# A routed mixture of experts: the token lists of the later experts scattered to device memory instead of multiplied out on TensorE

## Chip, cores and metric

The kernel runs on one core of one Trainium2 chip. The metric is device time in microseconds (us), lower is better. TensorE (PE) does the matmuls, with its weight loads shown apart as PEld; VectorE is DVE, ScalarE is ACT, GpSimd is POOL, SyncE is SP. A trailing q (SPq) marks what an engine's sequencer does, such as issuing a DMA.

## What is computed

One gated block: cross-attention into a context, then a mixture of eight experts of which each token uses four. All is float32.

```python
x = x + tanh(g_xattn[0]) * xattn(layernorm(x), ctx_512, ...)      # 8 x 112 tokens, 512 wide
xn = layernorm(x).reshape(896, 512)
probs = softmax(xn @ router_w)                                    # 8 experts
gates = top 4 of probs, normalised to sum 1, zero elsewhere
h1 = silu(xn @ w1[e]); h2 = silu(h1 @ w2[e]); out_e = h2 @ w3[e]  # 512 -> 1024 -> 1024 -> 512
x = x + tanh(g_ffn[0]) * sum over e of gates[:, e] * out_e
```

## The kernel before

`build_attention` runs first and leaves the updated x in `acc`; the change does not touch it. `build_experts` follows, in two stages.

**Routing.** SP loads constants (L1029 to L1032, `iota` last), four weight units, and writes x to the output and zeros and the normalised rows `xn2` to the device-memory tables `out` and `xn_rows` (semaphore `rows_stored`). PE waits for all constants (`route_loaded`), turns each of the seven 128-token blocks and multiplies it with the router. DVE ranks the logits, makes `mask` and `gates`, and PE makes each token's position in each expert's list by matmuls against a triangle of ones. DVE then writes `pos_tab` and `row_tab`.

**A list.** An expert's list is 512 slots (CAP), in four blocks of 128; a slot holds a token number and a gate, or, when it is empty, a padding row and zero. Before, it is a product: for each of the seven token blocks DVE compares `iota` with the positions (`hot`, L1217, a 128x512 one-hot tile, three buffers), and PE multiplies the one-hot with four columns of `row_tab`. For list 0 that is one wide matmul a block (L1357) and four small turns; for each later list it is `lists_of`, four matmuls a block into `bank_t` (L1340), which stand in PE's order between the matmuls of the item before, after its groups m = 2 to 8. `make_list` (L1230 to L1237, at m = 9) turns the sums into row indices and gates.

**Items.** A hardware loop runs over the items: eight experts, plus one for each expert with more than 512 tokens (none here, so there are eight items). Each engine has its own copy of the loop. In an item PE does 16 groups m (m = 0 to 7 the first layer, twelve matmuls each; m = 8 to 15 the second, 24 each) and then four blocks of the third layer, 24 matmuls each. Every product is three passes over float32 split in a high and a low part (L34 to L36). An item is 448 or 512 tokens wide in the first two layers, by `by_width`. Weights come in 16 units of 512 KB an item through four buffers `raw`; ACT makes `w_hi`, DVE `w_lo`; SP loads unit u+4 when unit u is split (`unit_lo`). For each m ACT makes `h_full` and `h_hi` (waiting for the `h_lo` of two groups before), DVE `h_lo` (semaphore `h_ready`), and PE waits before group m for the `h_lo` of group m-3. POOL gathers the next item's rows by four indirect DMAs (L1072) once DVE has written `idx_next`, later adds this item's four result blocks to the output by indirect DMAs (L1081), waits for them to land and frees `y_sb` (`y_free`).

## Time and profile before

| | us |
|---|---|
| median of 3 runs (1387.06 to 1388.19) | 1387.68 |
| the profiled execution, its own time | 1383.28 |
| its span in the profile | 1381.2 |
| PE busy | 1278.1 (93% of the span) |
| DVE busy | 715.2 (52%) |
| ACT busy | 655.0 (47%) |
| POOL busy | 379.6 (27%) |

The stages read from the timeline: attention until 587.7 us, routing until PE's first expert matmul at 640.15 us, then the eight items until about 1381 us. A busy time of PE counts overlapping matmuls once, so an engine that is shown busy through a whole stretch has no idle gap there; how fast the stretch goes is read from the distance between the starts of its matmuls.

### The profile page before, as it was taken

The page shows a single profiled execution, that of the slowest core. Times are in us where ns is not written, and L with a number is a line of the kernel's source. Part 1 is how long each engine was busy: PE and PEld are TensorE (multiplying, and loading weights), DVE is VectorE, ACT ScalarE, POOL GpSimd, SP SyncE. Part 2 cuts the span into 40 slices and gives each one's busy share as a digit, 9 for nine tenths or more (in the row PEclk, how much of TensorE's full clock was granted, in tenths as well). Part 3 has the DMA queues.
Part 4 walks back from the last instruction along what each step waited for, and adds up shares of the span by engine and source line. Part 5 has one row for each costly group of instructions (what it writes and reads, how often), then busy time and mean ns, then how long its engine had stood idle before and what let it go on. Part 6 is the DMA issues. An engine that isn't in the chain of part 4 may idle for free.

```text
span 1381.2 us, 17823 instructions
## 1 busy us (share of the span) xinstructions
PE 1278.1 (93%) x5985; PEld 1064.1 (77%) x5986; DVE 715.2 (52%) x1265; ACT 655.0 (47%) x1245; POOL 379.6 (27%) x354
## 2 busy tenths in 40 slices
PE   5878989898989899966999999999999999999996
PEld 4667867787678667854878889989899888898885
DVE  4886748765876576555442344434434344343432
ACT  4566546645664566432343344444444444444432
POOL 2783347434642554231101100111001110111011
PEclk9898999999999999957999999999999999999998
DMA  5100001000100000063343343453534434444232
GB/s 187 54 27 28 1 27 54 28 1 28 54 28 0 28 14 1 0 241 107 114 138 70 121 137 76 136 122 121 153 76 134 119 97 133 95 137 129 84 121 46
DMA packets 44553, 112.74 MB, mean 82 GB/s; under 512 B 5988, under 2 KB 13022, under 8 KB 44504
## 3 DMA queue, kind: packets, MB, share of 16 engines
q1 hardware_dynamic: 36296, 93.76, 20.9%
q0 software_dynamic: 7488, 17.83, 6.7%
q8 instruction: 27, 0.44, 0.1%
q10 hardware_dynamic: 720, 0.53, 0.1%
q14 instruction: 22, 0.18, 0.0%
HBM read 97.94 MB, written 14.16 MB: 81 GB/s over the span
## 4 chain that ended last, share of the span: by engine, by line
PE 54%; DVE 1%; DMA 1%; issue 0%; POOL 0%; SPq 0%; ACT 0%; ACTq 0%; POOLq 0%; DVEq 0%
PE bank_h L34 13%; PE bank_h L36 12%; PE bank_h L35 12%; PE bank_y L34 4%; PE bank_y L35 4%; PE bank_y L36 4%; PE bank_t L1340 1%; PE bank_t L1350 1%; PE bank_t L1311 1%; PE bank_h L1318 0%; DMA iota<-in_iota 0%; DMA xg<-xn_rows,idx_next 0%; PE bank_t L1357 0%; SPq L1031 0%; PE bank_y L1350 0%
## 5 line engine op out<-in xcount | busy, mean ns | idle before, releaser
L1284 DVE TENSOR_TENSOR h_lo<-h_full,h_hi 128x512 fp32r<-128x512 f32 x128 | 88.6, 692 | 366.6 <-ACT h_hi L1132 366.6
L1131 ACT ACTIVATE h_full<-bank_h 128x512 f32<-128x512 f32 x128 | 76.6, 599 | 304.0 <-PE bank_h L36 304.0
L34 PE MATMUL bank_h<-h_hi,w_hi 128*128 128x512 f32 (+1 forms) x512 | 198.0, 387 | 0.0
L36 PE MATMUL bank_h<-h_hi,w_lo 128*128 128x512 f32 (+1 forms) x512 | 195.0, 381 | 0.0
L35 PE MATMUL bank_h<-h_lo,w_hi 128*128 128x512 f32 (+1 forms) x512 | 194.5, 380 | 0.0
L1212 DVE TENSOR_TENSOR w_lo<-raw,w_hi 128x1024 fp32r<-128x1024 f32 x128 | 155.3, 1224 | 30.6 <-ACT w_hi L1106 30.6
L1081 POOL DMA_INDIRECT out_x<-y_sb,idx x32 | 50.5, 1579 | 343.4 <-ACT y_sb L1144 343.4
L1106 ACT ACTIVATE w_hi<-raw 128x1024 fp32r<-128x1024 f32 x132 | 138.4, 1063 | 13.0 <-DMA raw<-in_units 13.0
L244 POOL TENSOR_TENSOR turned<-turned,sin_q 128x448 f32<-128x448 f32 x96 | 121.8, 1293 | 77.5 <-ACT turned L331 77.5
L278 POOL TENSOR_TENSOR probs<-probs,rinv 112x375 f32<-112x375 f32 x128 | 103.7, 813 | 140.6 <-DVE rinv L526 140.6
L1072 POOL DMA_INDIRECT xg<-xn_rows,idx_next x36 | 38.2, 1060 | 325.6 <-DVE idx_next L1236 317.4
L352 ACT ACTIVATE probs<-bank_b,nmax 112x375 f32<-112x375 f32 x128 | 73.5, 575 | 85.9 <-DVE nmax L522 85.9
L36 PEld LDWEIGHTS bank_h<-h_hi,w_lo 128*128 128x128 f32 x512 | 96.1, 188 | 16.9
L35 PEld LDWEIGHTS bank_h<-h_lo,w_hi 128*128 128x128 f32 x512 | 96.2, 188 | 15.3
L34 PEld LDWEIGHTS bank_h<-h_hi,w_hi 128*128 128x128 f32 x512 | 96.2, 188 | 15.0
L34 PE MATMUL bank_y<-w_hi,h_hi 128*128 128x512 f32 x256 | 103.4, 404 | 3.0 <-DVE w_lo L1212 3.0
L34 PE MATMUL bank_h<-xT_hi,w_hi 128*128 128x512 f32 (+1 forms) x256 | 101.9, 398 | 2.4 <-issue 2.4
L35 PE MATMUL bank_y<-w_lo,h_hi 128*128 128x512 f32 x256 | 101.5, 396 | 0.0
L36 PE MATMUL bank_y<-w_hi,h_lo 128*128 128x512 f32 x256 | 101.4, 396 | 0.0
L35 PE MATMUL bank_h<-xT_lo,w_hi 128*128 128x512 f32 (+1 forms) x256 | 98.0, 383 | 0.0
L36 PE MATMUL bank_h<-xT_hi,w_lo 128*128 128x512 f32 (+1 forms) x256 | 97.9, 382 | 0.0
L513 DVE TENSOR_TENSOR roped<-roped,turned 128x448 f32<-128x448 f32 x96 | 88.7, 960 | 0.0
(230 smaller groups left out, 2647.4 us busy)
## 6 DMA issues: line engine op xcount, KB each, us to landing
raw<-in_units SPq DMA_DIRECT2D x132, 512.0 KB, 3.5
wo<-in_wo SPq DMA_DIRECT2D x16, 256.0 KB, 2.8
wq_raw<-in_wq SPq DMA_DIRECT2D x15, 256.0 KB, 3.1
wc_raw<-in_wc SPq DMA_DIRECT2D x15, 192.0 KB, 3.3
out_x<-acc SPq DMA_DIRECT2D x1, 1792.0 KB, 12.1
xn_rows<-xn SPq DMA_DIRECT2D x1, 1792.0 KB, 12.7
acc<-in_x SPq DMA_DIRECT2D x3, 512.0 KB, 6.7
wqr<-in_wqr SPq DMA_DIRECT2D x16, 96.0 KB, 2.3
```

The source lines that it names most:

```text
L34: mm(out, lhs_hi, rhs_hi, start=first, stop=False)
L35: mm(out, lhs_hi, rhs_lo, start=False, stop=False)
L36: return mm(out, lhs_lo, rhs_hi, start=False, stop=last)
L244: pool.tensor_tensor(v, v, sin_q[:, i:i + 1, :].to_broadcast([P, B // 2, S]), ALU.mult).then_inc(sine_ready, 1)
L278: pool.tensor_tensor(probs[:, hh, :], probs[:, hh, :], rinv[:, hh:hh + 1].to_broadcast([S, L]), ALU.mult).then_inc(prob_ready, 1)
L352: nc.scalar.activation(probs[:, hh, :], score_bank(b, hh)[0:S, 0:L], ACT.Exp, bias=nmax[:, hh:hh + 1], accum_out=rowsum[:, hh:hh + 1]).the ...
L513: v.tensor_tensor(roped[:, c, i, :], roped[:, c, i, :], turned[:, c, i, :], ALU.add).then_inc(rope_ready, 1)
L1081: pool.indirect_dma_start(sum_rows, bass.IndirectOffsetOnAxis(ap=idx[:, i:i + 1], axis=0), y_sb[:, i, :], None, compute_op=ALU.add).then_i ...
L1106: nc.scalar.activation(w_hi[:, u % RING, :], raw[:, u % RAW, :], ACT.Copy).then_inc(unit_hi, 1)
L1131: nc.scalar.activation(h_full[:, m % 2, :], bank_h[m % 3][:, :], ACT.Silu)
L1212: v.tensor_tensor(w_lo[:, u % RING, :], raw[:, u % RAW, :], w_hi[:, u % RING, :].bitcast(F32), ALU.subtract).then_inc(unit_lo, 1)
L1284: v.tensor_tensor(h_lo[m // FK][:, m % FK, 0:CAP], h_full[:, m % 2, 0:CAP], h_hi[m // FK][:, m % FK, 0:CAP].bitcast(F32), ALU.subtract).th ...
```

## The change

Only list 0 is still a product. The lists of all later items are made by stores. At routing DVE works out for every token and item a destination row `dest` in a new device-memory table `list_rows` (1024 rows an expert, then spare rows to which tokens that don't use the expert go) and an `entry` of two numbers, token and gate. SP first fills the table with padding entries by one copy, `list_init`, which stands behind `iota` and ahead of the weight loads; three constants (`entry`, `spare`, `slot_base`; 896, 448 and 224 bytes a partition) are loaded ahead of `iota`. POOL scatters list w+1 by seven indirect DMAs of 128 rows of 8 bytes (`store_list`), the first right after the gather of item 0, the others after each item's gather. SP loads a list (512 rows of 8 bytes, one DMA) between the weight units 5 and 6 of an item, waiting for the stores to land; DVE copies it to indices and gates at m = 8 (`next_list`). DVE also waits at m = 0 of each item until the stores of `dest_cur` and `entry_cur` have landed, before it fills them again (`pick_entries`). The one-hot tiles and `lists_of` leave the item loop, and the tables that the extra items needed leave routing.

```diff
@@ -860,6 +860,7 @@
 AHEAD = 4
 RING = 8
 ROWS = TOK + CAP
+LIST = 2 * CAP
...
+        list_rows = nc.dram_tensor("list_rows", [E * LIST + NIT * TOK, 2], F32, kind="Internal").ap()
...
-        pos_tab = sb("pos_tab", [P, NIT, NT])
-        row_tab = sb("row_tab", [P, NIT, NT, 4], F32R)
+        pos_tab = sb("pos_tab", [P, NT])
+        row_tab = sb("row_tab", [P, NT, 4], F32R)
+        entry = sb("entry", [P, NIT, NT, 2])
+        entry_cur = sb("entry_cur", [P, NT, 2])
+        dest = sb("dest", [P, NIT, NT], U32)
+        dest_cur = sb("dest_cur", [P, NT], U32)
+        loaded = sb("loaded", [P, BLK, 2])
+        bases = sb("bases", [1, NIT], mybir.dt.int32)
...
+                              (expert_id, "expert_id"), (pad_row, "pad_row"), (entry, "entry"), (spare, "spare"), (slot_base, "slot_base")):
                 sp.dma_start(dst[:], io[name]).then_inc(route_loaded, 16)
             sp.dma_start(iota[:], io["iota"].partition_broadcast(P)).then_inc(route_loaded, 16)
+            sp.dma_start(list_rows[0:E * LIST, :], io["list_init"]).then_inc(list_cleared, 16)
...
+                at = sp.value_load(bases[0:1, bass.ds(w + 1, 1)], min_val=0, max_val=(E - 1) * LIST + CAP)
                 for u in range(NU - AHEAD):
                     sp.wait_ge(unit_lo, NU * w + u + 1)
                     sp.sem_inc(load_begins, 1)
                     load(e, u + AHEAD)
+                    if u == 1:
+                        sp.wait_ge(list_stored, 16 * NT * w + 16 * NT)
+                        sp.wait_ge(idx_ready, w + 1)
+                        sp.sem_inc(load_begins, 1)
+                        sp.dma_start(loaded[:], list_rows[bass.ds(at, CAP), :].rearrange("(i p) c -> p i c", p=P)).then_inc(list_loaded, 16)
...
+            def store_list(n):
+                pool.wait_ge(entry_ready, n)
+                pool.sem_inc(scatter_begins, 1)
+                for t in range(NT):
+                    pool.indirect_dma_start(list_rows, bass.IndirectOffsetOnAxis(ap=dest_cur[:, t:t + 1], axis=0), entry_cur[:, t, :], None).then_inc(list_stored, 16)
             gather(0)
+            pool.wait_ge(list_cleared, 16)
+            store_list(1)
             items = items_count(pool)
             with pool.Fori(0, items) as w:
                 gather(w + 1)
+                store_list(w + 2)
...
-            dve.wait_ge(route_loaded, 16 * 8)
+            dve.wait_ge(route_loaded, 16 * 11)
...
-            then(v.tensor_scalar(posm[:], bank_t[0:P, NT * E:2 * NT * E].rearrange("s (b e) -> s b e", e=E), 1.0, None, ALU.add))
-            then(v.tensor_tensor(posm[:], posm[:], mask[:], ALU.mult))
+            pos = bank_t[0:P, NT * E:2 * NT * E].rearrange("s (b e) -> s b e", e=E)
+            v.scalar_tensor_tensor(out=pos_tab[:], in0=pos[:, :, 0], scalar=1.0, in1=mask[:, :, 0], op0=ALU.add, op1=ALU.mult)
+            v.tensor_copy(posm[:], pos)
             v.tensor_copy(count[:], bank_t[:, 2 * NT * E:2 * NT * E + E])
-            v.tensor_scalar(pos_tab[:, 0:E, :], posm[:].rearrange("s b e -> s e b"), -1.0, None, ALU.add)
-            gates_by_expert = gates[:].rearrange("s b e -> s e b")
-            then(v.tensor_copy(row_tab[:, 0:E, :, 2], gates_by_expert))
-            then(v.tensor_tensor(row_tab[:, 0:E, :, 3], gates_by_expert, row_tab[:, 0:E, :, 2].bitcast(F32), ALU.subtract))
+            then(v.tensor_copy(row_tab[:, :, 2], gates[:, :, 0]))
+            then(v.tensor_tensor(row_tab[:, :, 3], gates[:, :, 0], row_tab[:, :, 2].bitcast(F32), ALU.subtract))
             dve.sem_inc(tables_ready, 1)
...
-            def hot(n, b):
-                dve.wait_ge(hot_used, NT * n + b + 1)
-                v.tensor_scalar(onehot[:, b % HOT, :], iota[:], pos_tab[:, bass.ds(n, 1), b], None, ALU.is_equal).then_inc(hot_ready, 1)
+            def hot(b):
+                dve.wait_ge(hot_used, b + 1)
+                v.tensor_scalar(onehot[:, b % HOT, :], iota[:], pos_tab[:, b:b + 1], None, ALU.is_equal).then_inc(hot_ready, 1)

             def copy_list():

                 dve.wait_ge(hot_used, NT + HOT)
...
-            def make_list(n):
-                if isinstance(n, int):
-                    dve.wait_ge(list_turned, 1)
-                else:
-                    dve.wait_ge(hot_used, NT * n + NT + HOT)
+            def first_list():
+                dve.wait_ge(list_turned, 1)
                 v.tensor_copy(lists[:], bank_t[:, 0:BLK * 4].rearrange("p (i c) -> p i c", c=4)).then_inc(list_step, 1)
-                dve.wait_ge(list_step, 4 * n + 1)
+                dve.wait_ge(list_step, 1)
                 v.tensor_scalar(row_f[:], lists[:, :, 1], -1.0, 1.0, ALU.mult, ALU.add).then_inc(list_step, 1)
-                dve.wait_ge(list_step, 4 * n + 2)
+                dve.wait_ge(list_step, 2)
                 v.tensor_tensor(row_f[:], row_f[:], pad_row[:], ALU.mult).then_inc(list_step, 1)
-                dve.wait_ge(list_step, 4 * n + 3)
+                dve.wait_ge(list_step, 3)
                 v.tensor_tensor(idx_next[:], row_f[:], lists[:, :, 0], ALU.add).then_inc(idx_ready, 1)
-                v.tensor_tensor(gate_next[:], lists[:, :, 2], lists[:, :, 3], ALU.add).then_inc(list_step, 1)
+                v.tensor_tensor(gate_next[:], lists[:, :, 2], lists[:, :, 3], ALU.add).then_inc(gate_ready, 1)
+            def next_list(w):
+                dve.wait_ge(list_loaded, 16 * w + 16)
+                v.tensor_copy(gate_next[:], loaded[:, :, 1]).then_inc(gate_ready, 1)
+                v.tensor_copy(idx_next[:], loaded[:, :, 0]).then_inc(idx_ready, 1)
+            def pick_entries(n):
+                v.tensor_copy(dest_cur[:], dest[:, bass.ds(n, 1), :].rearrange("s o b -> s (o b)"))
+                v.tensor_copy(entry_cur[:], entry[:, bass.ds(n, 1), :, :].rearrange("s o b c -> s (o b) c")).then_inc(entry_ready, 1)
...
-                hot(0, b)
+                hot(b)
             copy_list()
-            make_list(0)
+            first_list()
+            by_expert = "s b e -> s e b"
+            then(v.tensor_tensor(slot[:], posm[:].rearrange(by_expert), slot_base[:], ALU.add))
+            v.tensor_copy(entry[:, 0:E, :, 1], gates[:].rearrange(by_expert))
+            then(v.tensor_tensor(slot[:], slot[:], mask[:].rearrange(by_expert), ALU.mult))
+            then(v.tensor_tensor(dest[:, 0:E, :], slot[:], spare[:, 0:E, :], ALU.add))
+            v.tensor_copy(dest[:, E, :], dest[:, 0, :])
+            v.tensor_copy(entry[:, E, :, 1], gates[:, :, 0])
+            v.tensor_copy(dest_cur[:], dest[:, 1, :])
+            v.tensor_copy(entry_cur[:], entry[:, 1, :, :]).then_inc(entry_ready, 1)
...
-            pick = sel[0:P].unsqueeze(1).to_broadcast([P, NT, E, E])
-            v.tensor_tensor(pair[:], pick, posm[:].unsqueeze(2).to_broadcast([P, NT, E, E]), ALU.mult)
-            then(v.tensor_tensor(pair2[:], pick, gates[:].unsqueeze(2).to_broadcast([P, NT, E, E]), ALU.mult))
...
-            then(v.tensor_reduce(rank[:], pair[:], AX_X, ALU.add))
...
-            then(v.tensor_reduce(gate_ovf[:].rearrange("s q b -> s b q"), pair2[:], AX_X, ALU.add))
-            then(v.tensor_copy(row_tab[:, E:2 * E, :, 2], gate_ovf[:]))
-            v.tensor_tensor(row_tab[:, E:2 * E, :, 3], gate_ovf[:], row_tab[:, E:2 * E, :, 2].bitcast(F32), ALU.subtract)
...
+            then(v.tensor_scalar(bases_f[:], items_f[:], float(LIST), None, ALU.mult))
+            then(v.tensor_scalar(bases_f[:, E:2 * E], bases_f[:, E:2 * E], float(CAP), None, ALU.add))
+            v.tensor_copy(bases[:], bases_f[0:1, :])
+            v.tensor_scalar(n_items[:], n_ovf[0:1, :], float(E), None, ALU.add)
+            then(v.tensor_copy(experts[:], items_f[0:1, :]))
...
+                    if m == 0:
+                        dve.wait_ge(list_stored, 16 * NT * w + 16 * NT)
+                        pick_entries(w + 2)
                     if m == FK // 2:
                         dve.wait_ge(y_free, w + 1)
-                        dve.wait_ge(list_step, 4 * w + 4)
+                        dve.wait_ge(gate_ready, w + 1)
                         v.tensor_copy(idx[:], idx_next[:])
                         v.tensor_copy(gate[:], gate_next[:]).then_inc(cur_ready, 1)
-                    if m < NT:
-                        hot(w + 1, m)
-                    if m == NT + LAG:
+                    if m == FK:
                         dve.wait_ge(cur_ready, w + 1)
-                        make_list(w + 1)
+                        next_list(w)
...
-            def lists_of(n, b):
-                pe.wait_ge(hot_ready, NT * n + b + 1)
-                for i in range(BLK):
-                    last = mm(bank_t[:, 4 * i:4 * i + 4], onehot[:, b % HOT, i * P:(i + 1) * P],
-                              row_tab[:, bass.ds(n, 1), b, :].rearrange("s o c -> s (o c)"),
-                              start=(b == 0 and i == 0), stop=(b == NT - 1), skip_group_check=True)
-                last.then_inc(hot_used, 1)
...
-                        if LAG <= m < NT + LAG:
-                            lists_of(w + 1, m - LAG)
```

`posm` now holds the bare positions and `iota` counts from 1. The rest of the item table (`ovf_pair`, `ovf_at`, `sel`) stays in kind.

## Rows read from the trace of the kernel before

**Rows 1.** The page: span, busy time of PE, and the chain that ended last by engine.
```profile
span 1381.2 us, 17823 instructions
PE 54%; DVE 1%; DMA 1%; issue 0%; POOL 0%; SPq 0%; ACT 0%; ACTq 0%; POOLq 0%; DVEq 0%
```
**Rows 2.** Busy time by stretch; columns: stretch, length, PE, PEld, DVE, ACT, POOL, clock, DMA share, GB/s.
```profile
640.15:734.60 94.45, 91.45 (x408) 74.15 (x409) 36.59 (x50) 36.55 (x55) 7.23 (x6) 0.98 0.38 117
829.00:915.60 86.60, 86.60 (x430) 76.95 (x429) 36.39 (x50) 38.68 (x58) 10.87 (x8) 1.00 0.43 121
1088.50:1183.00 94.50, 94.50 (x430) 76.81 (x429) 36.50 (x50) 38.50 (x58) 10.29 (x8) 1.00 0.39 111
```
**Rows 3.** Timeline of PE around a list product, 448 wide: start, duration, line.
```profile
846.93 0.37 PE L36 MATMUL bank_h<-xT_hi,w_lo 128*128 128x448 f32 x1
847.14 0.50 PE L1340 MATMUL bank_t<-row_tab,onehot 128*128 x4
...
848.00 0.37 PE L36 MATMUL bank_h<-xT_hi,w_lo 128*128 128x448 f32 x1
...
848.61 0.37 PE L36 MATMUL bank_h<-xT_hi,w_lo 128*128 128x448 f32 x1
```
**Rows 4.** The same, 512 wide, item 0.
```profile
653.05 0.39 PE L36 MATMUL bank_h<-xT_hi,w_lo 128*128 128x512 f32 x1
...
654.20 0.39 PE L36 MATMUL bank_h<-xT_hi,w_lo 128*128 128x512 f32 x1
...
654.90 0.39 PE L36 MATMUL bank_h<-xT_hi,w_lo 128*128 128x512 f32 x1
```
**Rows 5.** Groups of instructions by line: count, then busy us and mean ns.
```profile
L1340 PE MATMUL bank_t<-row_tab,onehot 128*128 x224 | 28.0, 230 | 0.0
```
**Rows 6.** Timeline at the start of routing: the issue of constants, and PE's first matmul.
```profile
590.43 0.43 SPq L1031 DMA_DIRECT2D pad_row<-in_pad_row  x1
590.91 0.43 SPq L1032 DMA_DIRECT2D iota<-in_iota  x1
595.89 1.97 PE L1318 MATMUL bank_h<-ident,xn 128*128 128x128 f32 x8 [9.21 <-DMA iota<-in_iota]
```
**Rows 7.** DMA in the window 587.7 to 591.0 us.
```profile
DMA packets 724, 0.18 MB, mean 56 GB/s; under 512 B 468, under 2 KB 724, under 8 KB 724
q1 hardware_dynamic: 724, 0.18, 26.0%
```
**Rows 8.** DMA in the window 600 to 622 us, busy tenths in 40 slices.
```profile
DMA  9999999999999999999999998310000000000000
```
**Rows 9.** Timeline of DVE from the positions to the first one-hot.
```profile
620.85 0.22 DVE L1201 TENSOR_SCALAR posm<-bank_t 128x56 f32<-128x56 f32 x1 [1.16 <-PE bank_t L1331]
622.28 3.02 DVE L1217 TENSOR_SCALAR onehot<-iota,pos_tab 128x512 fp32r<-128x512 f32 x7 [0.23 <-DVE row_tab L1207]
```
**Rows 10.** POOL's gathers and scatters: timeline of item 0 and of item 1.
```profile
632.98 0.96 POOL L1072 DMA_INDIRECT xg<-xn_rows,idx_next  x1 [0.30 <-issue]
781.14 1.03 POOL L1072 DMA_INDIRECT xg<-xn_rows,idx_next  x1 [38.47 <-DVE idx_next L1236]
819.78 1.62 POOL L1081 DMA_INDIRECT out_x<-y_sb,idx  x1 [33.76 <-ACT y_sb L1144]
```
**Rows 11.** The gathers, then the scatters, of the whole run: issue to landing.
```profile
DMA to landing us min/median/max: 3.4/3.7/5.6
DMA to landing us min/median/max: 4.5/4.8/7.0
```
**Rows 12.** Timeline of item 0: DVE's first h_lo, ACT's weight unit 6, SP's first weight loads.
```profile
645.75 0.69 DVE L1284 TENSOR_TENSOR h_lo<-h_full,h_hi 128x512 fp32r<-128x512 f32 x1 [6.69 <-ACT h_hi L1132]
660.95 1.06 ACT L1106 ACTIVATE w_hi<-raw 128x1024 fp32r<-128x1024 f32 x1
635.35 87.37 SPq L1027 DMA_DIRECT2D raw<-in_units  x20
```
**Rows 13.** Waits from 735 us on: who waited for whom, total, times, longest.
```profile
ACT w_hi L1106 <- DMA raw<-in_units: 11.1, 7, 1.6
```

49 lines of the change are left out of this document (29 added, 20 removed).

## The prediction

> **What bounds the kernel now.** I read the page first: a span of 1381.2 us, and a chain that ended last in which PE has 54% of the span and no other engine more than 1% [rows 1]. Then the busy time by stretch, one stretch an item. In the items after the first PE is busy through the whole stretch, 86.60 of 86.60 us in a 448-wide item and 94.50 of 94.50 in a 512-wide one, while DVE, ACT and POOL stand at 36 to 39 and 11 us and the DMA engines at some 0.4 of their time [rows 2]. So in the item loop, 741 of 1381 us, time goes away only when PE has less to do, and an added wait costs something only if it gets through to PE. Only item 0 has a hole in PE, 3.0 us (94.45 less 91.45), which lies at its third layer and which nothing here touches. Last I read the routing stage instruction by instruction, since there each engine waits in turn and a microsecond added to the chain is one added to the time.
>
> **Removed: the list products on PE.** The timeline shows what one token block costs between two groups of matmuls. In a 448-wide item the last matmul ahead of the product starts at 846.93 and the third one behind it, the same pass of the next step, at 848.00, which is 1.07 us; the next such step, with no product in it, goes from 848.00 to 848.61, 0.61 us. The product cost 0.46 us [rows 3]. In a 512-wide item it is 654.20 - 653.05 = 1.15 us against 654.90 - 654.20 = 0.70, so 0.45 [rows 4]. I take 0.45, with 0.44 to 0.46 as bounds for the rounding. There are 224 such matmuls in fours [rows 5], 56 products, seven in each of eight items: 56 x 0.45 = **-25.2 us** (24.6 to 25.8). The rows give PE no idle time there, neither before nor behind the product, so nothing else stands to fill what is taken out. What could: PE must not start group m before the `h_lo` of group m-3. ACT takes two activations for a group, DVE one subtraction and at times a weight split; both are busy for less than half of each item [rows 2], so a group of twelve matmuls that comes 0.45 us sooner doesn't outrun them.
>
> **Removed from DVE:** seven 128x512 comparisons and the list arithmetic of each item. DVE isn't the bound, so 0.
>
> **Added ahead of `iota`.** PE's first routing matmul starts at 595.89, after 9.21 us of idle time that the landing of `iota` ended; `iota` was issued at 590.91, one issue slot of 0.48 us behind `pad_row` [rows 6]. Three more constants go ahead of it: 3 x 0.48 = **+1.4 us**, all on the chain, as PE works through its seven blocks without a pause afterwards. Their bytes (about 196 KB) add to the same queue. The DMA engines were only 26% busy up to 591 us with packets of this kind [rows 7], so I take nothing for the bytes; the upper bound is that they move no faster than this window's 56 GB/s, 196 / 56 = 3.5 us in place of 1.4. So 1.4 to 3.5.
>
> **Added behind `iota`:** the copy that fills `list_rows`, 64 KB, and with it everything that SP issues later in routing comes some 2 us later. The cover is this: the engines are full until about 613.8 us and idle from about 615.4 us on (the 40 slices are 0.55 us each) [rows 8], and the first one-hot, which needs all those stores, starts at 622.28 [rows 9]. That is a reserve of 6.9 us. Cost 0; beyond the reserve each microsecond would count.
>
> **Changed on DVE in routing.** Between the positions (620.85) and the first one-hot (622.28) lie 1.43 us [rows 9]: six small instructions, in a chain with waits. After the change the positions become `pos_tab` in one instruction, and one step with its wait (an instruction of 0.22 us and the gap behind it) and one unwaited instruction drop out, and the two table writes are an eighth as wide: **-0.4 us** (0.2 to 0.6). Behind list 0, DVE's table work is about as long as before (the wide products for extra items go, the `dest` chain comes); it ends while the gather of item 0 is still landing, so 0 either way.
>
> **Added: POOL's stores, and two waits on them.** An indirect DMA occupies POOL for 0.96 us (gather) to 1.62 us (accumulating scatter) plus 0.30 us to the next, and lands 3.7 us (gather) or 4.8 us (scatter, at most 7.0) after its issue [rows 10, 11]. A plain scatter of eight-byte rows isn't in the trace; I bound it by these two. Seven cost 8.8 to 13.4 us of POOL. In items 1 and later they follow the gather, which itself comes one group sooner. In item 1 the gather began at 781.14 and the first result scatter at 819.78 [rows 10], 38.6 us apart; gather and stores need 14 to 19. DVE's wait for them is at the next item, SP's too. Hidden, cost 0; POOL would be late only if a store took over 4.8 us, which is (38.6 - 5.0) / 7.
>
> Item 0 is the tight place. The last gather starts at 632.98 [rows 10]; with the +1.0 us of the routing stage the stores start near 635.3, the last one is issued at 642.9 to 646.8, and lands 3.7 to 7.0 us later: 647 to 654 us. DVE waits for them at m = 0, where it is at 646.4 + 1.0 [rows 12]. Behind it on DVE are the `h_lo` of group 1 and weight unit 4; ACT waits for that `h_lo` at group 3 and PE at group 4. The last matmul of group 3 starts at 653.05 before [rows 4]; 0.23 us on, less the one product that stands ahead of it, plus 1.0, group 4 will start at 653.8. DVE needs 1.0 us after the landing. So the cost is 0 up to a landing at 652.8 and at most 1.2 us for one at 654. As a plain scatter needs no read of its target in the DMA's arithmetic, it is nearer to the gather: **0**.
> SP waits at the same point, with the loads of weight units 6 and 7 behind it. They were issued in one go from 635.35; unit 6 is first used by ACT at 660.95 [rows 12]. Issued at 648 to 655 and landed 4 to 5 us later, they still come in time, barely at the late end. Later lists are landed long before SP asks. The load of a list is 512 packets; at 26% of 16 engines over 3.3 us for 724 packets, 19 ns each [rows 7], that is 0.6 us of the engines, ahead of a weight load. ACT already waits 11.1 us for weights in seven waits [rows 13] that never reach PE. Cost 0.
>
> **A rule that speaks against the change.** The Trainium skill, DMA: Bandwidth & Descriptors, Specifications, says that below 512 bytes a DMA engine reads, modifies and writes its target. All list stores are of 8 bytes. By that rule a store would be nearer to the accumulating scatter than to the gather, and the item-0 wait would be 1.2 us and not 0; no row here shows a small write to device memory.
>
> **Sum.** -25.2 + 1.4 - 0.4 = -24.2 us. The profiled execution took 1383.28 us, so it would take 1359.1. The median of the runs shown stands 4.4 us above it, at 1387.68; I expect the same offset: 1363.5 us, 1.7% faster. The likeliest case has its own range from 1387.68 - 25.8 + 0.8 less 1 for the spread of runs, 1361.7, to 1387.68 - 24.6 + 3.3 + 1.2 = 1367.6.
>
> **Rivals.**
> *A, the stores of list 1 land late.* Place: DVE's wait at m = 0 of item 0 and SP's beside it. For it: the seven stores begin only when the gather is done, 10 us ahead of the wait, and eight-byte writes are unpriced. Against: later items have 30 us and more of room. Beyond 652.8 us every microsecond is PE's. A landing at 655 to 665 costs 2 to 12 us: 1366 to 1376.
> *B, the two list copies move in eight-byte packets and hold up SP's queue.* This is the one that can end slower. The fill of the table is 8192 rows of 8 bytes; both sides are one contiguous run, so I expect few large packets: the constants `router` and `before` would alone be 1536 packets if they went by their innermost rows of 32 bytes, and the window counts 724 for all loads in it [rows 7]. If it goes row by row, at 19 ns it is 8192 x 0.019 / 16 = 9.7 us, 2.8 over the reserve of 6.9: 1366. A packet between two memories may cost more. At p ns it costs 0.512 p - 6.9 us; it eats the whole gain at p = 61 and makes the kernel slower by over 0.2% from 66: 1390 or more.
> *C, the gain is smaller because something else fills the gaps,* such as PE waiting for ACT and DVE at group starts. For it: ACT, DVE and PE hand over three groups deep only. Against: their load of less than half [rows 2]. If a third to a half were lost: 1372 to 1376.
> *D, POOL is late in every item,* stores above 4.8 us each. Each microsecond over costs 7 an item: at 5.5 us a store 5 us an item, 8 items, and some 1403. Against: more than three times the scatter's time.
>
> **Chances.** Likeliest case 0.72; A 0.11; B 0.07, of which 0.03 slower, 0.01 near even and 0.03 little lost; C 0.07; D 0.03, of which 0.02 slower. A measurement here can tell a change of about 0.2%, 2.8 us, from none. Faster by more: 0.72 + 0.11 + 0.03 + 0.07 = 0.93; within: 0.02; slower: 0.05. The range, 1361 to 1372 us, holds the likeliest case, the cheap ends of A and B, and leaves out the far ends of both, half of C, and D, some 0.17 together.
>
> **What will show it.** Line L1340 gone and each item's stretch shorter by 3.2 us, 83.4 and 91.3, with PE still busy throughout: the main term. `iota` landing about 1.4 us later and the first expert matmul at about 641.2: the front. The seven stores' mean time on POOL and their landing, and in item 0 the time of DVE's second `h_lo` against PE's group 4: A. The packet count under 512 bytes, higher by some 12,000 (9 x 7 stores of 128 rows and 8 loads of 512) and not by 20,000: B. The prediction is wrong if PE shows idle time at group starts in items 1 to 7, or if the first one-hot waits for the stores of rows.

## The result, and the profile after

The changed kernel takes 1345.6 us (median of 4 runs, 1344.9 to 1350.43), the one before 1387.37 us beside it (4 runs, 1386.71 to 1388.19). The ratio is 0.9706, with a 95% interval of 0.9682 to 0.973: 2.9% faster. The forecast was 1363.5 us, 1.7% faster, with a range of 1361 to 1372. The direction was right; the gain was 41.8 us where 24.2 were forecast, and the time lies below the range.

The profiled executions took 1383.28 us before and 1344.91 after. Their spans, 1381.2 and 1343.1 us, differ by 38.1 us, and it is this difference that the rows can explain. Of the 3.7 us between this and the 41.8, 3.4 are the place of the profiled executions among the runs (the one before stood 4.1 us under its median, the one after 0.7) and 0.3 lie around the span.

The page after, against [rows 1]: span, chain by engine, and the packet count of all DMA.

```profile
span 1343.1 us, 17262 instructions
PE 53%; DVE 1%; DMA 1%; issue 0%; POOL 0%; SPq 0%; ACT 0%; POOLq 0%; DVEq 0%; ACTq 0%
DMA packets 51260, 113.16 MB, mean 84 GB/s; under 512 B 12548, under 2 KB 19710, under 8 KB 51208
```

PE is still what bounds the kernel. Now the busy time by stretch, against [rows 2], same columns. The stretches here run from the first matmul of an item to that of the next: item 0 (512 wide), item 1 (512), item 2 (448), item 5 (512).

```profile
639.56:735.80 96.24, 93.70 (x400) 76.23 (x401) 33.63 (x42) 36.65 (x55) 18.56 (x17) 0.96 0.52 127
735.80:825.90 90.10, 90.10 (x401) 73.72 (x400) 33.37 (x42) 38.53 (x57) 18.11 (x15) 1.00 0.49 116
825.90:907.70 81.80, 81.80 (x401) 73.63 (x400) 33.44 (x42) 38.52 (x57) 18.77 (x15) 1.00 0.57 129
1071.30:1161.40 90.10, 90.10 (x402) 73.72 (x401) 33.38 (x42) 38.53 (x57) 18.09 (x15) 1.00 0.46 117
```

From item 1 on PE has no idle time in either kernel, and the clock is at its upper level in both. The matmul records of an item fell from 430 to 401 or 402: the 28 product matmuls are gone. But the stretches are 81.80 and 90.10 us, not the 83.4 and 91.3 that the prediction gave. With PE busy throughout in both, the rest must be in how fast it works. The timeline of PE shows it; these are successive starts of the same pass of one step, 448 wide in item 2 and 512 wide in item 1.

```profile
840.13 0.36 PE L36 MATMUL bank_h<-xT_hi,w_lo 128*128 128x448 f32 x1
840.73 0.36 PE L36 MATMUL bank_h<-xT_hi,w_lo 128*128 128x448 f32 x1
841.33 0.36 PE L36 MATMUL bank_h<-xT_hi,w_lo 128*128 128x448 f32 x1
...
738.34 0.39 PE L36 MATMUL bank_h<-xT_hi,w_lo 128*128 128x512 f32 x1
739.02 0.39 PE L36 MATMUL bank_h<-xT_hi,w_lo 128*128 128x512 f32 x1
739.71 0.39 PE L36 MATMUL bank_h<-xT_hi,w_lo 128*128 128x512 f32 x1
```

Three matmuls take 0.60 us where they took 0.61 to 0.62 ([rows 3]: 848.00 to 848.61), and 0.685 where they took 0.70 [rows 4]. Nothing in the diff touches these matmuls. Over the whole run the medians for three matmuls are 0.616 and 0.700 us before, 0.600 and 0.687 after.

The front, against [rows 6] and [rows 9]: `iota` (L1047), the fill of the table (L1048), the first weight loads (L1042), PE's first routing matmul, the positions, the first one-hot.

```profile
592.35 0.43 SPq L1047 DMA_DIRECT2D iota<-in_iota  x1
592.82 0.60 SPq L1048 DMA_DIRECT2D list_rows<-in_list_init  x1
593.46 2.00 SPq L1042 DMA_DIRECT2D raw<-in_units  x4
...
595.54 1.97 PE L1360 MATMUL bank_h<-ident,xn 128*128 128x128 f32 x8 [8.84 <-DMA iota<-in_iota]
...
620.50 0.17 DVE L1234 SCALAR_TENSOR_TENSOR pos_tab<-bank_t,mask 128x7 f32<-128x7 f32 x1 [1.17 <-PE bank_t L1373]
621.38 3.02 DVE L1248 TENSOR_SCALAR onehot<-iota,pos_tab 128x512 fp32r<-128x512 f32 x7 [0.23 <-DVE row_tab L1238]
```

`iota` is issued 1.44 us later than before and PE starts 0.35 us earlier. The list stores, which rival A was about: POOL's first and last store of list 1, DVE's first `h_lo`, its passage of the wait at m = 0 and its next `h_lo`, SP's load of the list, and PE's group 4.

```profile
633.52 0.99 POOL L1101 DMA_INDIRECT list_rows<-entry_cur,dest_cur  x1 [0.30 <-issue]
641.18 0.97 POOL L1101 DMA_INDIRECT list_rows<-entry_cur,dest_cur  x1 [0.30 <-issue]
...
645.44 0.69 DVE L1325 TENSOR_TENSOR h_lo<-h_full,h_hi 128x512 fp32r<-128x512 f32 x1 [6.93 <-ACT h_hi L1164]
646.54 0.17 DVE L1275 COPY dest_cur<-dest 128x7 uint32 x1 [0.40 <-DMA list_rows<-entry_cur,dest_cur]
646.67 0.17 DVE L1276 COPY entry_cur<-entry 128x14 f32 x1
648.19 0.69 DVE L1325 TENSOR_TENSOR h_lo<-h_full,h_hi 128x512 fp32r<-128x512 f32 x1 [1.34 <-ACT h_hi L1164]
...
646.61 0.38 SPq L1069 DMA_DIRECT2D loaded<-list_rows  x1
...
652.36 0.39 PE L34 MATMUL bank_h<-xT_hi,w_hi 128*128 128x512 f32 x1
```

DVE waits 0.40 us for the stores, and its next `h_lo` still waits for ACT. The last line is the first matmul of PE's group 4, which starts with no idle time before it. The 63 stores of the run by duration (ns, min/median/max), and from issue to landing:

```profile
L1101 POOL DMA_INDIRECT list_rows<-entry_cur,dest_cur x63: 954/977/1975, 633.5 to 1288.8; - x63
DMA to landing us min/median/max: 3.4/6.6/11.2
```

Two places show a change that the prediction has no line for. In item 0 PE has a hole ahead of its third layer in both kernels, 3.0 us before and 2.5 after; behind it the granted clock falls in the profile of the changed kernel and not in that of before. The same 6 us, first after, then before (the clock is the third number from the end):

```profile
710.00:716.00 6.00, 5.12 (x15) 4.07 (x16) 5.23 (x5) 3.72 (x5) 0.00 (x0) 0.72 0.49 122
710.00:716.00 6.00, 3.00 (x16) 2.22 (x15) 2.48 (x4) 3.41 (x6) 0.00 (x0) 1.00 0.28 90
```

And at the end, the closing DRAIN on POOL, first before, then after:

```profile
L869 POOLq DRAIN  x1: 5617/5617/5617, 1375.4 to 1375.4; - x1
L870 POOLq DRAIN  x1: 3088/3088/3088, 1339.8 to 1339.8; - x1
```

**The 38.1 us by stretch.** An item is taken from its first matmul to that of the next.

| stretch | before | after | difference |
|---|---|---|---|
| start to first expert matmul | 640.15 | 639.56 | -0.6 |
| item 0 | 99.28 | 96.24 | -3.0 |
| items 1 and 5 (512 wide) | 94.49, 94.53 | 90.11, 90.11 | -8.8 |
| items 2, 3, 4, 6 (448 wide) | 86.44 to 86.49 | 81.79 | -18.7 |
| item 7, to its last matmul | 94.29 | 89.87 | -4.4 |
| last matmul to the end | 12.6 | 10.1 | -2.5 |

These add up to -38.0. An item loses 4.4 to 4.7 us; the products explain 3.1 of it. The experiments are about the other 1.3 to 1.6, and after that about the stores, the front and the end.

### The profile page after: what moved, and what is told of

Its sections match the earlier page's. It is cut to its first block, busy times and chain, and to the rows that moved or that the text cites. A ratio compares the mean times of both kernels' runs of the same rounds, so it can differ in the third digit from the quotient of the medians.

```text
span 1343.1 us, 17262 instructions
## 1 busy us (share of the span) xinstructions
PE 1243.9 (93%) x5761; PEld 1040.5 (77%) x5762; DVE 689.6 (51%) x1204; ACT 654.9 (49%) x1245; POOL 449.3 (33%) x417
## 4 chain that ended last, share of the span: by engine, by line
PE 53%; DVE 1%; DMA 1%; issue 0%; POOL 0%; SPq 0%; ACT 0%; POOLq 0%; DVEq 0%; ACTq 0%
PE bank_h L34 12%; PE bank_h L36 12%; PE bank_h L35 12%; PE bank_y L34 5%; PE bank_y L36 4%; PE bank_y L35 4%; PE bank_t L1383 1%; PE bank_t L1353 1%; PE bank_h L1360 0%; SPq L1046 0%; DMA xg<-xn_rows,idx_next 0%; PE bank_t L1390 0%; DMA iota<-in_iota 0%; POOL xg L1094 0%; POOL out_x L1113 0%
## 5 line engine op out<-in xcount | busy, mean ns | idle before, releaser
L34 PE MATMUL bank_h<-h_hi,w_hi 128*128 128x512 f32 (+1 forms) x512 | 193.4, 378 | 0.0
L34 PE MATMUL bank_h<-xT_hi,w_hi 128*128 128x512 f32 (+1 forms) x256 | 97.2, 380 | 2.4 <-issue 2.4
```

Source lines behind the costliest of these rows:

```text
L34: mm(out, lhs_hi, rhs_hi, start=first, stop=False)
```

## Experiments

Each was timed beside the kernel before, on the chip that it ran on. Where one figure is given for a time, the kernel ran once. Such a time tells little by itself; the lengths of the items are firmer, as in most kernels those of one width differ by less than 0.2 us from item 1 on, and where they don't it is said.

### Products or placement

The smaller `pos_tab` and `row_tab` and the new small tiles together move everything that is allocated behind them: `xT_hi` goes from byte 132352 of a partition to byte 131808, 544 lower, with `xT_lo`, the `h` tiles and `y_sb`; the weight tiles in front stay. So the theory was that the spacing of the matmuls hangs on where their operands lie, and the rival that the change works some other way (less traffic on DVE, other waits, the loop's code).

**b_pad32** is the kernel before with 32 unused bytes a partition.

```diff
+        shift = sb("shift_pad", [P, 8])
         routing = ExitStack()
```

> The kernel before, with an unused tile of 32 bytes a partition allocated behind the list tables, so that all tiles behind it (the one-hots, xg, xT, h_full, h1, h2, y_sb) lie 32 bytes higher; the matmul operands xT and h then start at 32 modulo 64 as in the changed kernel, where before they start at 0. Theory placement: three passes of the first two layers take 0.600 us (448 wide) and 0.687 (512 wide) in place of 0.615 and 0.701, and the time falls by 9 to 13 us. Rival, the one-hots and products slow their neighbours: this kernel still has them, so 0.615 and 0.701 stay and the time is that of before within 1 us. Third: placement matters, but not modulo 64: no change here, a change in the run with the exact placement.

Measured: 1383.87 us (10 runs, 1382.38 to 1385.77) against 1385.44, ratio 0.999 (0.998 to 1.0001). The two medians can't be told apart. In the profile a 448-wide item takes 85.93 us and a 512-wide one 94.19, 0.5 and 0.3 less than before, so the spacing moves a little with 32 bytes that nothing uses, but not down to 0.600: neither of the first two expectations, but near the third.

**b_moved** keeps the whole work of before, products included, and puts the tiles behind the tables at exactly the addresses of the changed kernel.

```diff
-        row_tab = sb("row_tab", [P, NIT, NT, 4], F32R)
+        shift = sb("shift_pad", [P, 312])
...
         y_sb = sb("y_sb", [P, BLK, D])
+        row_tab = sb("row_tab", [P, NIT, NT, 4], F32R)
```

> The kernel before, with row_tab allocated last and a filler in its place, so that every tile from the one-hots to y_sb lies at the very address that it has in the changed kernel (544 bytes lower). All list products and one-hots remain. Theory placement: time falls by 9 to 13 us, to some 1375 to 1378; what is left to the changed kernel, 28 to 31 us, is the list products and routing. Rival, products and one-hots slow their neighbours: no change, 1387.

Measured: 1376.88 us (4 runs, 1375.31 to 1377.96), ratio 0.9937 (0.9912 to 0.9961). The items take 85.0 and 93.5 us, 1.5 and 1.0 less than before. Item 2, then a timeline of PE in it, the same pass of successive steps, a product between the first two:

```profile
835.54:920.55 85.01, 85.01 (x430) 76.73 (x429) 36.41 (x50) 38.52 (x57) 10.74 (x8) 1.00 0.44 123
...
842.55 0.36 PE L36 MATMUL bank_h<-xT_hi,w_lo 128*128 128x448 f32 x1
843.61 0.37 PE L36 MATMUL bank_h<-xT_hi,w_lo 128*128 128x448 f32 x1
844.21 0.36 PE L36 MATMUL bank_h<-xT_hi,w_lo 128*128 128x448 f32 x1
```

0.60 from step to step, and 1.06 with a product between: the spacing of the changed kernel with the product's 0.46 still there.

**a_pad544** is the changed kernel with 544 unused bytes, which put the operands back where they were before.

```diff
+        shift = sb("shift_pad", [P, 136])
         routing = ExitStack()
```

> The changed kernel with an unused tile of 544 bytes a partition, so that the one-hots to y_sb lie where they lay before. Theory placement: three passes go back to 0.615 and 0.701 us and the time is 9 to 13 us above the changed kernel's, some 1355 to 1359. Rival: no change, 1345.

Measured: 1357.84 us (4 runs, 1356.75 to 1358.58), ratio 0.9801 (0.9778 to 0.9825), profiled span 1355.5. Two steps of its timeline and the stretch of item 2:

```profile
840.19 0.37 PE L36 MATMUL bank_h<-xT_hi,w_lo 128*128 128x448 f32 x1
840.81 0.37 PE L36 MATMUL bank_h<-xT_hi,w_lo 128*128 128x448 f32 x1
```
```profile
829.00:912.35 83.35, 83.35 (x402) 73.71 (x401) 33.44 (x42) 38.52 (x57) 17.89 (x15) 1.00 0.54 127
```

Spacing as before, 0.616, and the items at 83.35 and 91.43 us: what the prediction gave for the change (83.4 and 91.3). The difference from before is 3.12 us a 448-wide item, 0.446 a product.

**a_products** is the changed kernel with seven groups of four product matmuls an item put back; their result goes unused.

```diff
                         last.then_inc(h_done, 1)
+                        if 2 <= m < NT + 2:
+                            for i in range(BLK):
+                                mm(bank_t[:, 4 * i:4 * i + 4], onehot[:, 0, i * P:(i + 1) * P], row_tab[:, m - 2, :],
+                                   start=(m == 2 and i == 0), stop=(m == NT + 1), skip_group_check=True)
```

> The changed kernel with 28 matmuls of the shape of the list products put back into PE's order in each item, at the same places, on fixed operands and with no wait; their result isn't used, and lists are still made by stores. By the prediction's main term, 56 x 0.45 = 25.2 us more than the changed kernel, some 1371, with the three-pass spacing unchanged at 0.600 and 0.687. Rival, that the products slowed the neighbouring matmuls through the whole item: 36 to 38 us more, and 0.615 and 0.701.

Measured: 1373.51 us (4 runs, 1372.63 to 1374.54), ratio 0.9912 (0.9888 to 0.9936). The items take 85.01 and 93.4 to 93.6 us, spacing 0.600 and 0.687: 3.2 to 3.5 over the changed kernel. Item 2:

```profile
835.69:920.70 85.01, 85.01 (x429) 76.74 (x428) 33.38 (x42) 38.51 (x57) 19.23 (x15) 1.00 0.54 124
```

The eight items together take 27 us more in the profile than in the changed kernel, where 25.2 were expected and 36 to 38 by the rival. With the two kernels themselves these fill a square: products or not, by old or new placement. In 448-wide items it reads 86.47, 85.0, 83.35, 81.79: the products are worth 3.1 to 3.2 us and the placement 1.5 to 1.6, whether or not the other is there. In 512-wide items it reads 94.5, 93.5, 91.43, 90.11: the products are worth 3.1 by the old placement and 3.3 to 3.5 by the new one, the placement 1.0 with products and 1.3 without, so there the two are not quite independent. Item 2 of b_moved and item 2 of a_products take the same 85.01 us with DVE busy for 36.41 and 33.38 us and POOL for 10.74 and 19.23, which leaves nothing to the rival of less traffic on DVE. That settles the item loop.

### What in the placement counts

Five more kernels move tiles of the changed kernel, each with an unused tile as in a_pad544. **a_pad32**, **a_pad128**, **a_pad192** and **a_pad512** put 32, 128, 192 and 512 bytes ahead of the routing tiles; **a_all32** puts 32 ahead of `raw`, so that weights and moving operands shift together.

```diff
+        shift_all = sb("shift_all", [P, 8])
         raw = sb("raw", [P, RAW, UNIT])
```

> The changed kernel with the tiles from the one-hots on 32 bytes higher, weights where they are. If the residue of the moving operand's address decides by itself (its start is now a multiple of 64), the item periods rise from 81.79 and 90.11 us to 83.35 and 91.43, as with 544 bytes. If it is a larger step that decides: periods within 0.1 us of the changed kernel's.

> The changed kernel with the weight tiles and everything behind them 32 bytes higher, so that the distance of weights and moving operands is that of the changed kernel. If the distance of the two decides (they are read at the same time): periods 81.79 and 90.11 us. If the place of the moving operand decides by itself: as the run with the 32 bytes behind the weights, whatever that gives.

> The changed kernel with the tiles from the one-hots on 512 bytes higher, 32 bytes below their place in the kernel before. If only the place within 512 bytes or less decides: periods 81.79 and 90.11 us. If the absolute place or a larger step does: near 83.35 and 91.43.

> The changed kernel with the tiles from the one-hots on 128 bytes higher; the distance of the moving operands from the weight tiles is then 192 modulo 256 (64 in the changed kernel, 96 in the kernel before, 128 in the one with 32 bytes added to it). If only the distance modulo 64 counts: periods 81.79 and 90.11 us. If a larger step counts too: another value, possibly better than the changed kernel's.

> The same with 192 bytes, distance 0 modulo 256. If only the distance modulo 64 counts: periods 81.79 and 90.11 us. If weights and moving rows that start at the same residue get in each other's way: periods above these, up to 83.35 and 91.43 or worse.

Measured, with the others of this kind. Addresses are bytes in a partition, from the program's allocation; the last columns are medians of three matmuls, layers 1 and 2, and the usual time of an item, in us.

```
kernel                  w_hi    xT_hi   difference  three matmuls   item
                                        mod 256     448    512      448    512
before                  47776   132352   96         .616   .700     86.47  94.5   with products
b_pad32                 47776   132384  128         .611+  .695+    85.93  94.2   with products
b_moved                 47776   131808   64         .600   .687+    85.0   93.5   with products
a_pad544                47776   132352   96         .616   .700     83.35  91.43
a_pad32                 47776   131840   96         .616   .700     83.35  91.43
changed kernel          47776   131808   64         .600   .687     81.79  90.11
a_all32                 47808   131840   64         .600   .687*    81.78  90.09 or 91.26
a_pad512                47776   132320   64         .600   .687*    81.79  90.11 or 91.26
a_pad128                47776   131936  192         .607   .700     82.0   90.94
a_pad192                47776   132000    0         .608   .680     82.0   88.93
(+: a mixture, up to .015 to either side; *: .687 in the items of 90.1 us, .700 in those of 91.26)
```

The times were 1357.51, 1347.21, 1347.84, 1348.18 and 1343.01 us, in the order of the headings above. a_pad32 and a_all32 have `xT_hi` at the same byte, 131840, and differ by 1.57 us in a 448-wide item: the place of the moving operand does not decide by itself. The changed kernel and a_all32 share the distance between the weight tiles and the moving operand and agree within 0.02 us, which points to that distance. Differences of 96 are slow wherever they occur, 64 is fast in a 448-wide item, and 0 is the fastest in a 512-wide one. That isn't the whole rule. Two kernels with a difference of 64, a_pad512 and a_all32, have 512-wide items of two lengths within one execution. Items 1 and 5 of a_all32:

```profile
736.84:828.10 91.26, 91.26 (x402) 74.02 (x400) 33.39 (x42) 38.56 (x57) 18.42 (x15) 1.00 0.49 115
1073.44:1163.53 90.09, 90.09 (x402) 73.72 (x401) 33.37 (x42) 38.53 (x57) 18.09 (x15) 1.00 0.47 117
```

The tiles lie at the same addresses in both items, so in 512-wide items something besides the placement counts, and it is worth nearly as much as the 1.32 us put down to placement there. No 512-wide item from item 1 on took 91.26 us in the profiles of the changed kernel, after and a_again; a_pad32 and a_pad544 took 91.43 in all of theirs. The runs don't show what sets it.

The Trainium skill, TensorE: Matmul & The Clock Gate, Step-by-step: what each phase is for, says that the array has two independent read ports into SBUF, and that a load of the next weights takes no bandwidth from a running matmul. By that rule one would expect no placement to matter for these two reads. These runs don't say which accesses collide, nor whether they are PE's reads or the writes of other engines to the same tiles, only that 32 bytes of relative distance are worth 1.6 us in 82.

### The stores of list 1 made late

**a_stores_late** lets POOL fill an unused part of `y_sb` 24 times before the stores of list 1, which holds them back by some 16 us (12.6 had been expected).

```diff
             pool.wait_ge(list_cleared, 16)
+            for n in range(24):
+                pool.memset(y_sb[:, BLK - 1, :], 0.0).then_inc(late, 1)
+                pool.wait_ge(late, n + 1)
             store_list(1)
```

> The changed kernel with some 12.6 us of memsets on POOL between the gather of item 0 and the first list's stores. Rival A of the prediction as a dose: landing near 646.5 + 13 = 659.5 us. By the prediction's slack (landing up to about 652 free, then one for one through the second h_lo and PE's group 4) item 0 is 7 us longer, 103 in place of 96.2, and all later items unchanged. The other theory, that the hand-over three groups deep hides it: under 2 us.

Measured: 1356.52 us. Item 0 takes 106.21 us, 9.97 more than in the changed kernel, and the later items are unchanged. The timeline around the wait (last store, DVE behind it, the matmul of group 4), then three stretches with the clock as third number from the end: the start of item 0 in the changed kernel, the same here, and group 4 here.

```profile
656.95 0.97 POOL L1102 DMA_INDIRECT list_rows<-entry_cur,dest_cur  x1 [0.30 <-issue]
661.00 0.17 DVE L1279 COPY dest_cur<-dest 128x7 uint32 x1 [12.88 <-DMA list_rows<-entry_cur,dest_cur]
662.11 0.76 PE L34 MATMUL bank_h<-xT_hi,w_hi 128*128 128x512 f32 x1 [7.21 <-DVE h_lo L1329]
```
```profile
639.56:643.20 3.64, 3.64 (x9) 2.86 (x10) 0.00 (x0) 0.00 (x0) 1.99 (x3) 0.50 0.60 226
640.79:646.90 6.11, 6.11 (x14) 4.79 (x15) 0.00 (x0) 0.58 (x2) 5.48 (x12) 0.50 0.00 1
662.11:667.36 5.25, 5.25 (x12) 4.09 (x13) 3.33 (x4) 1.98 (x3) 0.00 (x0) 0.50 0.79 256
```

The chain is the one of the prediction: DVE's `h_lo` of group 1 is queued behind the wait, ACT and PE behind it, and PE starts group 4 1.1 us after the landing (1.0 had been taken). PE idles 7.21 us for 12.88 us of DVE's wait, so the first 5.7 us of the wait are covered; the landing from which PE would wait comes out at 661.0 - 7.2 = 653.8. That is 13.0 us after this run's first expert matmul at 640.79. The prediction had 652.8 - 641.15 = 11.65, and the changed kernel itself gives 652.36 - 1.1 - 639.56 = 11.7; the rest is the slower start of item 0 in this run.

The 9.97 us are not the hole alone. From the starts of the matmuls: +1.1 ahead of the hole, because the clock stayed at its lower level (0.50, 1.2 GHz) for 6.1 us from the start of the item and not for 3.6; +7.4 for the hole; +2.5 in group 4, which took 5.25 us at a clock of 0.50 where it took 2.75 in the changed kernel; +0.5 from there to the third layer; and -1.5 in the third layer, ahead of which the clock did not fall this time. So the hole cost its own length and 2.5 us of lower clock behind it, 9.9 us. The first and the last term go by the execution, and the matmuls of group 4 start 1.28 us apart by threes, not 0.69.

### The weights put ahead of the table's fill

**a_init_late** issues the fill of `list_rows` behind the first four weight loads.

```diff
-            sp.dma_start(list_rows[0:E * LIST, :], io["list_init"]).then_inc(list_cleared, 16)
             for u in range(AHEAD):
                 load(0, u)
+            sp.dma_start(list_rows[0:E * LIST, :], io["list_init"]).then_inc(list_cleared, 16)
```

> The changed kernel with the copy that fills the list table issued behind the four weight loads instead of ahead of them. The weight loads then follow iota at once, as in the kernel before. If it was this copy that kept their packets off iota's, iota takes near 4.9 us to land again and PE's first routing matmul comes 1.0 to 1.4 us later, 9.2 us after the first constant's issue (7.8 in the changed kernel). If the landing is set by something else: 7.8 to 8.4 again.

Measured: 1350.36 us. Its attention stage ended 2.4 us later than in the changed kernel's profile, which has nothing to do with the edit, so times are counted from the issue of `router` (587.71 in the changed kernel, 590.14 here). The timeline, and `iota`'s landing:

```profile
594.78 0.43 SPq L1047 DMA_DIRECT2D iota<-in_iota  x1
595.25 2.12 SPq L1042 DMA_DIRECT2D raw<-in_units  x4
599.78 1.97 PE L1360 MATMUL bank_h<-ident,xn 128*128 128x128 f32 x8 [10.64 <-DMA iota<-in_iota]
```
```profile
DMA to landing us min/median/max: 5.0/5.0/5.0
```

`iota` is issued at 4.64 in both. It lands 5.0 us after its issue here and 3.1 in the changed kernel (4.9 before, where the weight loads also follow at once), PE starts at 9.64 against 7.83, and the first expert matmul is at 53.64 against 51.86. So with the weight loads right behind it `iota` lands later, and the 0.6 us issue of the fill between them covers it. How much that is worth is not the same each time: in the six profiles where the weight loads follow at once (all variants of the kernel before, and this one) `iota` landed 4.9 to 5.1 us after its issue, in the eleven with the fill between 3.1 to 4.2, and in those PE started at 7.83 to 8.91. The profile of the changed kernel is at the good end; another execution of it (a_again) had 3.7 and 8.39. The cover is worth 0.7 to 2.0 us, not 1.8 in every execution.

### What sets POOL's closing DRAIN

**b_more_dmas** is the kernel before with 63 more gathers at its end, one after the other, as many indirect DMAs as the change adds. They lengthen the run; only the DRAIN behind them is of interest.

```diff
                 pool.wait_ge(scattered, 16 * BLK * (w + 1))
                 pool.sem_inc(y_free, 1)
+            for n in range(63):
+                pool.indirect_dma_start(spare_rows[:], None, xn_rows, bass.IndirectOffsetOnAxis(ap=idx_next[:, 0:1], axis=0)).then_inc(more, 16)
+                pool.wait_ge(more, 16 * (n + 1))
```

> The kernel before, with 63 further gathers of 128 rows into an unused tile on POOL behind the item loop, each waited for, so that POOL has issued 131 indirect DMAs as in the changed kernel, not 68. Only POOL's closing drain is read from it; the time grows by 63 gathers. If the number of indirect DMAs sets the length of the drain: 3.09 us as in the changed kernel. If not: 5.62 us as before.

Measured: 1612.45 us, and

```profile
L869 POOLq DRAIN  x1: 5783/5783/5783, 1604.5 to 1604.5; - x1
```

The DRAIN keeps about the length of before, 0.17 us over it. It is 5.617 us in b_pad32, b_moved and b_pad160, and 3.088 in every variant of the changed kernel, a_products and a_pad544 among them. So neither the placement nor the products nor the count of indirect DMAs sets it. What does was not found.

### Placement alone on the kernel before, and a version that beats both

**b_pad160** is the kernel before with 160 unused bytes, which makes its difference 0 modulo 256; **a_pad192_r** is a_pad192 again and **a_again** the changed kernel again, timed side by side.

```diff
+        shift = sb("shift_pad", [P, 40])
         routing = ExitStack()
```

> The kernel before, product matmuls and all, with one unused tile of 160 bytes a partition ahead of the routing tiles: the distance from w_hi to xT_hi goes from 84576 (96 over a multiple of 256) to 84736 (a multiple of 256). Placement theory: matmul spacings as in a_pad192, .608 and .680 us where before has .616 and .700, so a 448-wide item takes 86.47 - 1.35 = 85.1 us and a 512-wide one 94.5 - 2.5 = 92.0; four of each make 15.4 us, and the time is about 1372 us. Rival, the placement acts only beside the other edits of the change: periods as before, 1387 us.

> The changed kernel with an unused tile of 192 bytes a partition, as in a_pad192, timed now. Placement theory: periods 82.0 and 88.9 us, some 1341 to 1345 us, that is about 3 us faster than the changed kernel in the same call (448-wide items +0.2, 512-wide items -1.2, four of each: -4). Rival, the single run of a_pad192 was within the spread: no difference between the two medians. The closing DRAIN of POOL stays near 3.1 us, as in every variant of the changed kernel.

> The changed kernel itself, beside the other two on the same chip: 1344 to 1351 us as measured already, periods 81.8 and 90.1 us, with some 512-wide items possibly at 91.3.

Measured, against 1385.59 us for the kernel before (9 runs): b_pad160 1376.48 (1374.93 to 1377.12), ratio 0.9935 (0.9915 to 0.9955); a_pad192_r 1343.61 (1339.68 to 1344.95), ratio 0.9698 (0.9681 to 0.9715); a_again 1347.24 (1346.2 to 1351.64), ratio 0.9729 (0.9708 to 0.9749). Item 1 of a_pad192_r, 512 wide, then items 1 (512) and 3 (448) of b_pad160:

```profile
733.22:822.15 88.93, 88.93 (x401) 73.70 (x400) 33.35 (x42) 38.52 (x57) 17.95 (x15) 1.00 0.49 119
```
```profile
740.17:832.64 92.47, 92.47 (x430) 76.83 (x428) 36.48 (x50) 38.52 (x57) 10.19 (x8) 1.00 0.38 113
918.62:1004.03 85.41, 85.41 (x429) 76.86 (x428) 36.40 (x50) 38.52 (x57) 10.81 (x8) 1.00 0.43 123
```

The highest of the five runs of a_pad192_r is below the lowest of a_again: 192 unused bytes make the changed kernel 3.6 us faster, as the items say (four 512-wide ones 1.2 us shorter, four 448-wide ones 0.2 longer: 4.0). On the kernel before, 160 unused bytes and no other edit give 9.1 us where 15.4 were expected. The 512-wide items gained 2.0 of the 2.5 expected; the 448-wide ones took 85.4 to 86.0 us, not 85.1, with three matmuls at 0.608 to 0.621, most often 0.620. So the sign carries over from one kernel to the other and the size only partly: the difference modulo 256 is not all that counts.

## Why the prediction was wrong, point by point

**The step that failed** is in "Removed: the list products on PE". After pricing the product it went on "so nothing else stands to fill what is taken out", asked only what could make the gain smaller, and let the rest of the item stand; the range took 24.6 to 25.8 us for the items on that footing. It looked for idle time and for waits. It took no account of the declarations in the diff: `pos_tab` and `row_tab` shrink, six new tiles come (`entry` to `bases`), and everything behind them moves by 544 bytes. In this kernel 96 groups of three matmuls an item, of layers 1 and 2, hang on that: 96 x 0.016 = 1.5 us in a 448-wide item and 96 x 0.013 = 1.2 in a 512-wide one, and measured 1.56 and 1.32. Over eight items that is 11.5 us, near half of the forecast gain again. b_moved and a_pad544 show it from both sides. The trace of before could not have priced it: it shows one placement only. It is the largest part of the miss and not the whole of it: a_pad544, where it is absent, still took 1357.84 us, 3 below the range, by the terms that follow.

**Where the 38.1 us went**, by cause: products -25.0 (56 x 0.446), placement -11.5, DRAIN -2.5, routing -0.6, clock in item 0 +1.4 (item 0 should have lost 3.1 + 1.3 = 4.4 and lost 3.0; its third layer, behind the hole, took 24.9 us where it took 23.4). The sum is -38.2. Against the forecast of -24.2 the profiled executions are off by 14 us: 11.5 of placement, 2.5 of DRAIN, 1.6 at the front, and 1.4 the other way. The other 3.7 us of the miss in the median are the offset of 4.4 us between profiled execution and median, taken over from before, which was 0.7 after.

**The products** were sized right: 0.45 forecast, 0.446 measured. Rival C, that other waits take the place of the products, fell: from item 1 on PE shows no idle time.

**Ahead of `iota`**, +1.4: PE started 0.35 us earlier and not later, though the delay of the issue was priced right. The three constants did move the issue by 1.4 us (4.64 against 3.22 from the issue of `router`). The prediction priced the bytes ahead of `iota` and the fill behind it, at nothing; it missed that what follows `iota` competes with it. The fill stands between `iota` and the weight loads, and `iota` lands in 3.1 us in place of 4.9. a_init_late takes this cover away and gets the 1.8 us back as a cost; the 3.1 is the best of eleven profiles, so in another execution the front gains less.

**DVE in routing**, -0.4: from the positions to the first one-hot 0.88 us in place of 1.43, that is -0.55, inside the range given. With the 0.35 of `iota` the first one-hot starts 0.90 us earlier, and the first expert matmul 0.59; 0.3 us were lost between the two, in small steps that the forecast had at 0.

**The stores** (rival A): POOL's time for one, 0.98 us, is that of a gather, as chosen; the landing, 6.6 us in the median and up to 11.2, is longer than that of gather and scatter (3.7 and 4.8, at most 7.0). The rule of the Trainium skill cited in the prediction, DMA: Bandwidth & Descriptors, Specifications, a read and a write back below 512 bytes, points at a slower store, and the median agrees with it in direction. But the trace has another reading: over the nine lists the first of the seven stores landed 3.95 us after its issue in the median, no later than a gather (4.1 in the changed kernel), the third 6.5 and the seventh 7.4. A single small store isn't slow here; the landing grows with the stores just ahead of it, and no run separates what they do to each other from other traffic. In item 0 the stores had landed by 646.5. PE's group 4 started at 652.36, not at the 653.8 of the forecast, so a landing past 651.3 would have held it: 4.8 us were left, and PE didn't wait. Counted from the first expert matmul that threshold is the predicted one within 0.1 us, and a_stores_late shows that beyond it a hole costs more than its length. Rival D fell with the store's time: POOL's busy time in an item rose to 18 us, against 10 to 11.

**Rival B**, copies in eight-byte packets: the packets under 512 bytes rose by 6560, not by 20,000, and not by 12,000 either. The software queue, which carries POOL's DMAs, has 2016 packets more, which is 63 x 32: 32 for a store of 128 rows (16 of 64 bytes, so eight rows each, and 16 of 4 bytes), not 128. The table's fill went in packets of 4096 bytes.

**The end and the clock** had no step. The DRAIN is 2.5 us of gain without a known cause. The clock in item 0 fell behind a hole of 2.5 us and did not behind one of 3.0 us. Over the 16 profiles of this study other than a_stores_late it fell in 11 and held in 5, in kernels of both kinds and behind holes of 2.3 to 3.1 us and of 2.2 to 3.3 us, so neither the change nor the length of the hole within these bounds decides it; the 1.4 us belong to the two profiles compared, not to the change.

## What to carry to other kernels

Read the declarations of a diff as well as its instructions: a tile that shrinks moves all that are allocated behind it, and where PE is busy throughout, the relative place of weight tiles and moving operands can show in the time of every matmul. Before crediting an edit with a gain, run the old work at the new addresses and the new work at the old ones; here that split 38 us into 25 of work and 11.5 of placement. It also pays to try a few paddings at the end: 192 unused bytes gave 3.6 us more, but by measurement, since no formula of these runs says which padding is best.

## What the runs showed of the hardware

Three 448-wide fp32r matmuls with their weight loads took 0.600 to 0.616 us and three 512-wide ones 0.680 to 0.700, at the same granted clock of 1.00, in versions of one kernel that differ in 32 to 192 bytes of relative distance in SBUF; at one placement 512-wide ones took 0.687 in one item and 0.700 in another. The 256 KB load of `iota` landed in 4.9 to 5.1 us with 2 MB of weight loads right behind it, in 3.1 to 4.2 with a 64 KB copy between. The first of seven 1 KB scatters landed in 3.95 us in the median, the seventh in 7.4. A hole of 7.2 us in PE cost 9.9 us, 2.5 of them through the lower clock behind it; after holes of 2.2 to 3.3 us the clock fell in 11 profiles and held in 5. POOL's closing DRAIN took 5.62 us in one kernel and 3.09 in the other, by a cause that 63 more indirect DMAs did not reproduce.
